# A two-layer gated recurrence between two expert layers on one core: a fixed order of TensorE's pieces per step, state kept in planes, the bias in the tanh, and a direct fp32 first tile

## The edit

The half-steps get one numbering from end to end, and for the steady tiles `steady_plan` places TensorE's pieces: in an even half-step one gate or up piece and at most one down, in an odd one up to two gate or up pieces; the stages' own products take the place of pieces. The silu, the two multiplies and the accumulations each get the first half-step that is still free on ScalarE or VectorE. The state, candidates and gates are kept in planes, [sequence, kind, step], and the scan takes 6 elements instead of 8. The recurrence's candidate bias goes from a TensorE product into the tanh. The read-out product reads a copy of the states that ScalarE gathers. The layer norms in front of the first layer take both factors from one set of statistics (`rstd_twice`). The first tile's expert layer takes the fp32 weights (one product each for gate and up, 128 columns), and the split into high and low follows between the first steps. The stores' semaphore is kept per buffer, `acc_a` has four buffers (so no copy of it is saved), and `hidden` five. Lines that are left out below change indices and waits to the new numbering.

```diff
+PIECES = ("g0", "g1", "g2", "u0", "u1", "u2")
+STEP0 = (26, HALVES + 45)
+JOB0 = -18
+def in1_at(d):
+    return HALVES * d
...
+        acc_a = [sb(f"acc_a{q}", [TOK, P]) for q in range(4)]
...
-        hist = [[sb(f"hist{l}{q}", [P, TOK, 5]) for q in range(2)] for l in range(LAYERS)]
...
+        hist = [[sb(f"hist{l}{q}", [P, 3, 3, STEPS]) for q in range(2)] for l in range(LAYERS)]
+        gates = [[sb(f"gates{l}{q}", [P, SEQS, 3, STEPS]) for q in range(2)] for l in range(LAYERS)]
...
-        out_stored = sem("out_stored")
+        out_stored = [sem(f"out_stored{q}") for q in range(2)]
...
+            d, k = divmod(K - STEP0[l], HALVES)
+            return (l, d, k // 2) if 0 <= d < TILES else None
...
+        def others():
+            units, act_slots, dve_slots = [0] * HALVES, set(), set()
+            for base, k, u in ((0, 15, 1), (0, 18, 2), (0, 20, 2), (26, 2, 2), (26, 11, 1), (26, 14, 2),
+                               (26, 16, 2), (44, 4, 2), (51, 10, 1), (51, 15, 1), (91, 10, 1), (91, 15, 1)):
+                units[base + k] += u
+            for base, ks in ((0, (16, 21)), (26, (0, 12, 17)), (44, (1,)), (51, (12, 13, 17)), (91, (12, 13, 17))):
+                act_slots.update(base + k for k in ks)
+            routing = (0, 1, 8, 15, 18, 25, 26, 28, 29, 32)
+            for base, ks in ((0, (0, 1, 8, 9)), (26, (3, 4, 5, 8)), (44, (5, 6)), (51, routing), (91, routing)):
+                dve_slots.update(base + k for k in ks)
+            return units, act_slots, dve_slots
+        def steady_plan():
+            units, act_slots, dve_slots = others()
+            def first_free(slots, k):
+                while k % HALVES in slots:
+                    k += 1
+                slots.add(k % HALVES)
+                return k
+            gate_up = [(p, j) for j in range(JOBS) for p in PIECES]
+            at, n, m = {}, 0, 0
+            taken = {k for k in range(HALVES) if units[k]}
+            downs = [(p, j) for j in range(JOBS) for p in ("da", "db")]
+            end = JOB0 + HALVES
+            for k in range(JOB0, end + HALVES):
+                due = len(gate_up) * (k - JOB0 + 1) / HALVES
+                if not k % 2 and k % HALVES not in taken and m < len(downs):
+                    (p, j) = downs[m]
+                    if at.get(("mult", j, p[1]), end + HALVES) + 2 <= k:
+                        taken.add(k % HALVES)
+                        at[p, j] = k
+                        m += 1
+                        if p == "db" and j % CHUNKS == CHUNKS - 1:
+                            for h in "ab":
+                                at["acc", j // CHUNKS, h] = first_free(dve_slots, k + 1)
+                room = 2 - units[k % HALVES] if k % 2 else 1
+                for first in (True, False)[:max(room, 1)]:
+                    if n < len(gate_up) and (first or n + 0.5 < due):
+                        p, j = gate_up[n]
+                        at[p, j] = k
+                        n += 1
+                        if p == "u2":
+                            at["silu", j] = first_free(act_slots, k + 1)
+                            for h in "ab":
+                                at["mult", j, h] = first_free(dve_slots, at["silu", j] + 1)
+            assert n == len(gate_up) and m == len(downs), (n, m)
+            return at
...
+        def packed(first):
+            at = {}
+            for j in range(JOBS):
+                for p in PIECES:
+                    at[p, j] = first + 2 * j
+                at["da", j] = at["db", j] = first + 2 * (j + BEHIND)
+            return at
+        def sequence(w):
+            if w == -1:
+                return with_slots(packed(ffn_a_at(0) + 16), w)
+            if w == 0:
+                return with_slots(narrow(40, 66), w)
+            if w < TILES - 1:
+                return {what: k + HALVES * w for what, k in steady.items()}
+            if w == TILES + 2:
+                return with_slots(packed(ffn_b_at(TILES - 1) + 16), w)
+            first = ffn_b_at(w - 3) + 17 if w > TILES - 1 else HALVES * w + JOB0 + 12
+            return with_slots(narrow(first, 66), w)
+        steady = steady_plan()
...
+        def at_step(buf, t, first):
+            return buf[:].rearrange("p g c t -> p (g c) t")[:, first:first + 6, t]
...
+        HI_AT, LO_AT = STEP0[0], STEP0[0] + 2
...
+            def rstd_twice(d):
+                pool.wait_ge(in1.sem["dve"], in1.past("dve", "moments", d))
+                pool.tensor_scalar(ve["xx"][:], mv["x"][:, 1:2], 1.0 + EPS, EPS * EPS, ALU.mult, ALU.add)\
+                    .then_inc(in1.sem["pool"], 1)
+                pool.wait_ge(in1.sem["pool"], in1.past("pool", "scaled", d))
+                pool.tensor_tensor(rs["xx"][:], ve["xx"][:], minus_half[:], ALU.pow).then_inc(in1.sem["pool"], 1)
...
+            def gather(stg, l, d):
+                act.wait_ge(h_ready[l], STEPS * (d + 1))
+                act.activation(hT[l][:].rearrange("p (s t) -> p s t", s=SEQS), hist[l][d % 2][:, 0:2, 2, :],
+                               ACT.Copy).then_inc(stg.sem["act"], 1)
...
-                        act.activation(
-                            hist[l][win.parity(pd)][:, SEQS * pt:SEQS * (pt + 1), 3:5],
-                            z.unsqueeze(2).to_broadcast([P, SEQS, 2]), ACT.Tanh, scale=-1.0)\
-                           .then_inc(c_ready[l], 1)
...
+                    pd, pt = (d, t - 1) if t else (d - 1, STEPS - 1)
+                    act.wait_ge(z_ready[l], STEPS * d + t + 1)
+                    z = zb[d % 3][:, t:TOK:STEPS]
+                    act.activation(
+                        hist[l][pd % 2][:, 1:3, 0:2, pt],
+                        z.unsqueeze(2).to_broadcast([P, SEQS, 2]), ACT.Tanh, scale=-1.0,
+                        bias=minus_bias[:, l:l + 1]).then_inc(c_ready[l], 1)
...
+                if k == 8:
+                    dve.wait_ge(in1.sem["pool"], in1.past("pool", "rstd_twice", d))
+                    normalise(xn[0], acc_a[d % 4], "x", "xx").then_inc(in1.sem["dve"], 1)
+                if k == 9:
+                    dve.wait_ge(in1.sem["pool"], in1.past("pool", "rstd", d))
+                    normalise(y0, acc_a[d % 4], "x", "x").then_inc(in1.sem["dve"], 1)
...
+                dve.wait_ge(dn_ready, FFNS * (w + 1) + e + 1)
+                if e == 0 and h == "b":
+                    dve.wait_ge(out_stored[d % 2], 32 * (d // 2))
...
-                        dve.tensor_tensor_scan(
-                            out=at_step(hist[l][q], t)[:, 0:8],
-                            data0=at_step(gates[l][q], t)[:, 0:8],
-                            data1=at_step(hist[l][win.parity(pd)], pt)[:, 2:10],
-                            initial=0.0, op0=ALU.mult, op1=ALU.subtract).then_inc(h_ready[l], 1)
...
+                    dve.tensor_tensor_scan(
+                        out=at_step(hist[l][q], t, 0), data0=at_step(gates[l][q], t, 0),
+                        data1=at_step(hist[l][pd % 2], pt, 2),
+                        initial=0.0, op0=ALU.mult, op1=ALU.subtract).then_inc(h_ready[l], 1)
...
-                if k == base + 4:
-                    pe.matmul(bank[:, 0:TOK], bv_row[:, l, :], ones[:], start=False, stop=False,
-                              skip_group_check=True)
...
+            def read_out(stg, l, d):
+                pe.wait_ge(stg.sem["act"], stg.past("act", "gathered", d))
+                pe.matmul(zb[d % 3][:, 2 * TOK:3 * TOK], hT[l][:], wo[:, l, :],
+                          start=True, stop=True, skip_group_check=True).then_inc(stg.sem["pe"], 1)
...
+            def gate_or_up(w, j, p):
                 e, ch = divmod(j, CHUNKS)
                 n = CH[ch]
-                c = slice(0, 2 * TOK) if wide(win, w, e) else span(on)
-                part, low = ((w_hi, 0), (w_hi, 1), (w_lo, 0))[p]
+                on = halves(w)
+                c = span(on)
+                g, p = "gu".index(p[0]), int(p[1])
+                if w == -1 and p:
+                    return
                 if g == 0 and p == 0:
...
-                               start=(g == 0 and p == 0), stop=(p == 2), skip_group_check=True)
-                if g == 1 and p == 2:
+                bank = gu[j % RING][0:n, g, c]
+                if w == -1:
+                    mm = pe.matmul(bank, w32[g][:, rows[j]], fT["a"][:], start=(g == 0), stop=True,
+                                   skip_group_check=True)
+                else:
+                    part, low = ((w_hi, 0), (w_hi, 1), (w_lo, 0))[p]
+                    mm = pe.matmul(bank, part[g][:, rows[j]], xs[w % 2][:, low, c],
+                                   start=(g == 0 and p == 0), stop=(p == 2), skip_group_check=True)
+                if g == 1 and (p == 2 or w == -1):
                     mm.then_inc(gu_ready, 1)
...
+                    pe.matmul(z, wh[:, l, :], hist[l][pd % 2][:, 0:2, 2, pt],
+                              start=False, stop=True, skip_group_check=True).then_inc(z_ready[l], 1)
+                for p in PIECES:
```

(216 more changed lines are left out.)

609 lines of the change are left out of this document (231 added, 378 removed).

## The computation

```python
def _L0_attn_ref(x, ...):                       # two such layers
    x_n = (x - mu) * rsqrt(var + EPS) * g + b
    uv = einsum('btd,ed->bte', x_n, W_in) + b_in   # u: gate, v: candidate
    def step(h, uv_t):
        gate = sigmoid(u_t)
        cand = tanh(v_t + h @ W_h.T + b_h)
        h_new = gate * cand + (1.0 - gate) * h
        y = h_new @ W_out.T + b_out
        return (h_new, y)
    _, ys = scan(step, h0, (u, v))              # 1024 steps, one after the other
    return x + transpose(ys)

def _L0_ffn_ref(x, ...):                        # 128 -> 352 -> 128, 1 shared and 8 routed, top 2
    shared = _ffn(xf, shared_gate, shared_up, shared_down)
    probs = softmax(xf @ gate_w.T); topw, topi = top_k(probs, 2); topw /= topw.sum()
    routed = sum over experts of _ffn(xf, gw, uw, dw) * comb[:, e]
    return shared + routed

x = x + 0.5 * _L0_ffn_ref(_layernorm(x))
x = x + _L0_attn_ref(_layernorm(x))
x = x + 0.5 * _L0_ffn_ref(_layernorm(x))
```

## Where the time went without the edit

| | |
|---|---|
| median of three runs | 1073.41 us |
| profiled execution | 1068.83 us, span 1067.0 us |
| TensorE matmul, weight load busy | 97%, 89% |
| VectorE, ScalarE, GpSimd busy | 63%, 49%, 22% |
| chain that ended last | TensorE 93%, VectorE 2%, ScalarE 1% |
| one state product, one tanh, one scan | 228 ns a pass (two passes), 175 ns, 177 ns |

### One profiled run, no edit

The page is one execution under the profiler, slowest core; times in us unless marked ns, Lnnn a source line. Parts: engine busy times, 40 slices in busy tenths (PEclk is TensorE's granted clock), DMA queues, the critical chain, the costliest instruction groups (busy, mean ns, idle before and its releaser), DMA issues.

```text
span 1067.0 us, 27406 instructions
## 1 busy us (share of the span) xinstructions
PE 1039.5 (97%) x9748; PEld 951.6 (89%) x9748; DVE 671.4 (63%) x3768; ACT 520.6 (49%) x2768; POOL 235.5 (22%) x582
## 2 busy tenths in 40 slices
PE   5899999999999999999999999999999999999998
PEld 4777899999999999999999999999999999998777
DVE  4534455667676777677676767677767766554335
ACT  4323454555555555555555555555555554443333
POOL 4202021313122222222131312222222211110110
PEclk9989999999999999999999999999999999999999
DMA  7000000000000000000000000000000000000000
GB/s 213 5 1 4 1 4 2 5 2 5 3 2 6 2 7 2 7 2 7 2 6 2 7 2 2 6 2 6 2 7 2 4 2 4 2 4 2 3 2 6
DMA packets 11677, 9.39 MB, mean 9 GB/s; under 512 B 1970, under 2 KB 10516, under 8 KB 11540
## 3 DMA queue, kind: packets, MB, share of 16 engines
q1 hardware_dynamic: 11540, 7.63, 2.5%
HBM read 6.58 MB, written 1.05 MB: 7 GB/s over the span
## 4 chain that ended last, share of the span: by engine, by line
PE 93%; DVE 2%; ACT 1%; POOL 1%; issue 1%; DMA 0%; SPq 0%; POOLq 0%; DVEq 0%; ACTq 0%
PE gu L830 34%; PE zb L875 33%; PE dn L852 21%; PE zb L786 1%; DVE hist L729 1%; ACT hist L545 1%; PE zb L772 1%; PE zb L778 1%; PE zb L775 1%; PE zb L796 1%; PE zb L769 1%; DVE w_lo L678 0%; PE zb L801 0%; DVE hidden L687 0%; DMA out<-acc_b 0%
## 5 line engine op out<-in xcount | busy, mean ns | idle before, releaser
L875 PEld LDWEIGHTS zb<-hist,wh 128*128 128x128 f32 x4096 | 613.8, 189 | 81.7 <-DVE hist L729 41.4
L875 PE MATMUL zb<-hist,wh 128*128 128x2 f32 x4096 | 647.1, 228 | 6.4 <-DVE hist L729 2.3
L545 ACT ACTIVATE hist<-zb 128x4 f32<-128x4 f32 x2048 | 359.4, 175 | 493.1 <-PE zb L875 473.1
L729 DVE TENSOR_TENSOR_SCAN hist<-gates,hist 128x8 f32<-128x8 f32 x2048 | 361.5, 177 | 354.1 <-ACT hist L545 307.3
L830 PE MATMUL gu<-xs,w_hi 128*128 128x256 f16 (+3 forms) x2160 | 480.3, 269 | 4.9 <-DVE w_lo L678 4.5
L852 PE MATMUL dn<-wd,hidden 128*128 128x128 f32 (+1 forms) x2028 | 397.2, 278 | 3.6 <-DVE hidden L687 3.4
L852 PEld LDWEIGHTS dn<-wd,hidden 128*128 128x128 f32 (+1 forms) x2028 | 307.1, 191 | 7.0 <-DVE hidden L687 5.0
L830 PE MATMUL gu<-xs,w_lo 128*128 128x256 f16 (+3 forms) x1080 | 288.5, 270 | 0.0
L830 PEld LDWEIGHTS gu<-xs,w_hi 128*128 128x128 f16 (+1 forms) x2160 | 268.7, 140 | 7.2 <-issue 5.9
L687 DVE SCALAR_TENSOR_TENSOR hidden<-gu,silu 128x128 f32<-128x128 f32 (+1 forms) x864 | 238.0, 276 | 18.6 <-ACT silu L552 17.9
L552 ACT ACTIVATE silu<-gu 128x256 f32<-128x256 f32 (+1 forms) x540 | 180.5, 334 | 38.1 <-PE gu L830 37.1
(11 more groups left out here) (106 smaller groups left out, 475.9 us busy)
## 6 DMA issues: line engine op xcount, KB each, us to landing
w<-expert_gate SPq DMA_DIRECT2D x4, 352.0 KB, 6.3
w<-expert_up SPq DMA_DIRECT2D x4, 352.0 KB, 6.9
x<-x SPq DMA_DIRECT2D x32, 32.0 KB, 2.1
wd<-expert_down SPq DMA_DIRECT2D x4, 256.0 KB, 6.2
out<-acc_b SPq DMA_DIRECT2D x32, 32.0 KB, 1.9
wd<-expert_down SPq DMA_DIRECT2D x2, 192.0 KB, 7.2
wi<-w_in SPq DMA_DIRECT2D x1, 256.0 KB
w<-shared_gate SPq DMA_DIRECT2D x1, 176.0 KB, 2.4
```

Of the source, the lines that this page charges most:

```text
L545: act.activation(hist[l][win.parity(pd)][:, SEQS * pt:SEQS * (pt + 1), 3:5], z.unsqueeze(2).to_broadcast([P, SEQS, 2]), ACT.Tanh, scale=-1.0)\
L729: dve.tensor_tensor_scan(out=at_step(hist[l][q], t)[:, 0:8], data0=at_step(gates[l][q], t)[:, 0:8], data1=at_step(hist[l][win.parity(pd)], ...
L875: pe.matmul(z, wh[:, l, :], hist[l][win.parity(pd)][:, SEQS * pt:SEQS * (pt + 1), 2], start=False, stop=True, skip_group_check=True).then_ ...
```

## Expected

The long stretch with both layers sets the time, bounded by product, tanh and scan at 0.857 us a step. Savings of 30 us there, 11 at the start and 4 at the end sum to 45 us: 1028 us, from 1005 to 1050.

## Measured

Slower: a run takes 53.7% more time than it did.

The changed kernel takes 1648.09 us (1647.4 to 1648.77) where the kernel before takes 1072.62 us: the ratio is 1.537, with a 95% interval of 1.534 to 1.540. The execution of 1636.87 us among the times of before lost the clock too, as did 9 of 27 later executions of that kernel (1636 to 1643 us at a granted clock of 0.56 to 0.57), and all of these are left out of the ratios.

What follows compares the result with a forecast made beforehand.

Steps and rivals of the forecast that it cites:

- The long stretch is bound by product, tanh and scan, at 0.857 us a step: Stretch with both layers: 0.857 us is the higher of two limits below 0.897 us a step; 0.865 us expected.
- the whole gain that was forecast: Whole kernel: 30 us from steps with both layers, 11 at the start and 4 at the end, 45 us in all.
- The bias product leaves TensorE, 0.3 us for each layer and tile: TensorE: removing the bias product saves two loads of 190 ns per layer and tile, leaving some 0.83 us a step.
- Pieces in a fixed order fit behind the steps: Steps with both layers: ordered pieces fit within 0.857 us; 0.865 us expected, with some odd half-steps running over.
- the 30 us of the sum: Long stretch: 0.03 us saved on each of about 950 steps with both layers, some 30 us.
- The 74 steps that each layer runs alone stay as they are: Both ends, where one layer runs alone: 74 steps for each layer, no change in time.
- The start is 11 us shorter and the end 4 us: First step near 37 us, 13 us less, 2 returned by later splits; end without a store wait, less routing blocking: 4 us.
- The rival that was named: Fixed pairs of VectorE operations delay every second scan by 0.1 us: step 0.93 us, about 1090 us; slower given 0.02.

## Looking back

### Why the prediction was wrong: every time was taken at the full clock, and the tanh was taken as unchanged

The main cause: near both ends, where only one half of the 256 columns is live (three tiles behind the first, two and a half near the end), the change computes the expert layer over that half alone. The kernel before ran gate, up and down over both halves, one of them zeros or old values. In the changed kernel TensorE's clock fell to 0.50 (1.2 GHz) before 34 us, in the gap between the first tile's expert layer and the steps, and stayed there until the last expert layer: 1648.09 us. With the products over both halves put back alone it fell in the same gap, but was back before 50 us and at 1.00 from 300 to 850 us: 1164.49 us. So 484 of the 575 us that the change cost hang on products whose results nobody reads. The other 92 us are about the price of the tanh's bias operand, which was 91 us with the clock kept up.

**The prediction's frame: one speed for TensorE.** It summed products and steps from stretches whose granted clock was 1.00 and never asked whether the change would keep it. A sign was there: the granted clock of the kernel before dips to 0.57 between 60 and 68 us, where one layer runs alone, and comes back:

```profile
60.00:68.00 8.00, 7.99 (x46) 6.99 (x45) 1.87 (x10) 2.09 (x11) 0.00 (x0) 0.57 0.00 0
68.00:72.00 4.00, 3.87 (x31) 2.98 (x30) 1.80 (x9) 1.14 (x7) 0.00 (x0) 1.00 0.00 0
```

The removal of the rule for both halves stood in the diff and went into neither the sum nor the rivals.

**"The long stretch is bound by product, tanh and scan, at 0.857 us a step."** Right as a bound, wrong in its size. The bias in the tanh is a per-partition operand, and it lengthens the tanh from 175 to 267 ns; the prediction took the tanh as unchanged. It lies on the chain of every step. At the full clock the changed kernel's step is 0.956 us and not 0.865; without the operand it is 0.864 us, as forecast. In the whole kernel, with those products put back and the gap filled with dense products, so that the clock is 1.00 in the long stretch, the operand is worth 1159.98 - 1069.17 = 91 us, twice the whole gain that was forecast. The price stood in the trace of the kernel before, for the same shape read from the same kind of buffer without and with an operand (groups by shape; the functions differ, a silu and a tanh):

```profile
L552 ACT ACTIVATE silu<-gu 128x128 f32<-128x128 f32 x144 | 39.5, 275 | 30.0 <-PE gu L830 29.4
...
L514 ACT ACTIVATE u_tanh<-zb,half_bu 128x128 f32<-128x128 f32 x32 | 11.6, 363 | 1.5 <-PE zb L778 1.5
```

The Trainium skill, "ScalarE: Activation LUTs", in the section "What ACT_TABLE_LOAD costs", says that each [128,1] pointer operand of an ACTIVATE adds about 93 ns. The rows agree: 92 ns on the recurrence's tanh, 88 ns on these two.

**"The bias product leaves TensorE, 0.3 us for each layer and tile."** Not measured apart, and small: the product was paid 32 times, the operand that took its place 2048 times, on the chain.

**"Pieces in a fixed order fit behind the steps."** Right. At the full clock and without the operand the step falls from 0.897 to 0.864 us, and 950 such steps are the 30 us of the sum.

**"The 74 steps that each layer runs alone stay as they are."** A term put at nothing with no row for it, and it failed. The first 74 scans span 90.5 us and the last 74 span 90.0 us in the changed kernel, against 64.7 and 62.8 before. With the products over both halves put back, the gap filled and the operand left out they still span 72.9 and 76.0 us.

**"The start is 11 us shorter and the end 4 us."** Right up to the first step and behind the last one: the first state product came at 34.8 us instead of 51.0, and the end behind the last one shrank from 35.6 to 30.3 us, partly at the half clock.

**The rival that was named**, VectorE's operations delaying every second scan, did not occur: with the operand out, the scans ran at the forecast pace with the same VectorE places.

**The rhythm as the culprit** was a natural suspect and is cleared. After 16 dense products at about 285 us the unchanged rhythm held the clock at 1.00 for 700 us. And the kernel before, made to wait once for 12.4 us, fell to 0.50 and was there until about 1440 us: 1536.27 us.

What stays open: with the products over both halves, the gap filled and the operand left out, the kernel took 1069.17 us, no faster than before. Its long stretch ran at the forecast pace; the 41 us above the predicted time lie at the two ends, most of them at the far one, where the last 448 scans took 272.3 us against 230.4 before. There the clock is at 0.88 from 850 to 950 us and at 0.66 from 950 to 1000, and the put-back products are packed twice as close as in the long stretch; the two were not separated. A plan that keeps the clock at the ends without that packing was not tried, and neither were the down products over both halves without gate and up.

### What to carry to other kernels

Before a change that removes TensorE work, read the granted clock slice by slice and ask which products hold it: work on zeros was worth 484 us here, and a long steady stretch may keep the half clock as faithfully as the full one. Judge a busy share only together with the clock; here TensorE was 97% busy at both. On a recurrence, price every operand of the chain's instructions by the step count: one product removed per tile and layer was paid for with 92 ns on each of its 64 steps.

### What the runs showed of the hardware

The granted clock has two lasting levels in the long stretch. With both layers running it was 1.00 or 0.50 from 300 to 850 us in every trace, under both orders of the pieces. What took it from one to the other shortly before was a wait in one run (down, 12.4 us of waiting) and a burst in another (up, 16 dense products). At 0.50 a step of both layers of the changed kernel takes 1.49 us (592 scans in 440 us), at 1.00 0.956 us. The tanh with its operand takes 267 ns at either level.

A fall does not need a wait. With the first gap filled and only gate and up over both halves, the clock fell between 110 and 120 us while TensorE was busy for 10.00 of 10.00 us; without the operand it fell at 119 us, with TensorE busy for all of the 9 us before. Those steps had few down products (8 passes in the 10 us, against 18 from 60 to 70 us, where the clock held). With the down products over both halves as well it was 1.00 from 100 to 300 us. The Trainium skill, "TensorE: Matmul & The Clock Gate", in the section "HAM oscillation — how this bites in real kernels", tells of a kernel whose clock falls because TensorE waits between bursts. The fall before 34 us in the changed kernel agrees with it (TensorE was busy for 1.88 of the 4 us from 28 us on); those between 110 and 120 us do not, and there the measurement decides. In the run with gate, up and down over both halves and the gap left, the clock came back from 0.50 to 1.00 between 46 and 50 us. The columns that the edit adds to gate and up there read zeros, and the down products that it adds load zeros as weights.
